# RoPE products taken straight from the projection's PSUM bank, with the sine product exchanged between the partition halves

## The edit

Instead of ScalarE's copy, VectorE reads the projection's PSUM bank twice with scalar_tensor_tensor instructions, each of which adds the bias and multiplies: one by the sine, one by the cosine. The sine product is what the two transfers move, and the sign of the sine table is swapped between its halves to fit. GpSimd waits for the transfers and adds. The products stand one slot earlier on VectorE than before, behind the V bias and ahead of `weights_high`, `reciprocals` and `negate`. The bank is released by the second product. `raw` becomes two rings of two buffers (cosine, sine), and `wt` becomes two tensors, the first of them one block shorter.

```diff
-SCORE_RING, TP_RING, RAW_RING, VRAW_RING, GU_RING, ACC_RING, Y_RING = 2, 2, 3, 1, 2, 4, 1
+SCORE_RING, TP_RING, SWP_RING, PART_RING, VRAW_RING, GU_RING, ACC_RING, Y_RING = 2, 2, 3, 2, 1, 2, 4, 1
...
-        wt = sb("wt", [P, 2, 2, TILES, 2 * P], F32R)
+        wt = [sb(f"wt{k}", [P, 2, TILES - 1 + k, 2 * P], F32R) for k in range(2)]
...
-        raw = sb("raw", [P, RAW_RING, HALF])
-        swp = sb("swp", [P, RAW_RING, HALF])
+        raw = sb("raw", [P, 2 * PART_RING, HALF])
+        swp = sb("swp", [P, SWP_RING, HALF])
...
             def swap(n, c):
-                sp.wait_ge(raw_ready, n + 1)
-                r = c % RAW_RING
+                sp.wait_ge(qk_lo, n + 1 if c == SWP_RING else n - c + SWP_RING)
+                take_waits(sp)
+                sp.wait_ge(parts_done, n + 1)
+                r, part = c % SWP_RING, PART_RING + c % PART_RING
                 for h in range(2):
-                    sp.dma_start(swp[64 * h:64 * h + 64, r, :], raw[64 - 64 * h:128 - 64 * h, r, :])\
+                    sp.dma_start(swp[64 * h:64 * h + 64, r, :], raw[64 - 64 * h:128 - 64 * h, part, :])\
                         .then_inc(swap_in[c], 16)
...
-                bank_user[0] = (raw_ready, n + 1)
+                bank_user[0] = (parts_done, n + 1)
...
-            def raw_out(n, c, head, bank=None):
-                act.wait_ge(pj_ready, n + 1)
-                act.wait_ge(qk_lo, n + 1 if c == RAW_RING else n - c + RAW_RING)
-                at = 2 * DH + 2 * (head % 2) + c % 2
-                nc.scalar.activation(raw[:, c % RAW_RING, :], mb[:, :] if bank is None else bank, ACT.Identity,
-                                     bias=bias_sb[:, head // 2 % 2, at:at + 1]).then_inc(raw_ready, 1)
...
-            def rotate_parts(heads, c):
-                dve.wait_ge(swap_in[c], heads * 32)
-                half = c // 2
-                cols, ring = slice(HALF * half, HALF * (half + 1)), c % RAW_RING
-                nc.vector.tensor_tensor(raw[:, ring, :], raw[:, ring, :], cos_t[:, cols], ALU.mult)
-                nc.vector.tensor_tensor(swp[:, ring, :], swp[:, ring, :], sin_t[:, cols], ALU.mult).then_inc(parts_done, 1)
+            def rotate_parts(n, c, head, bank=None):
+                dve.wait_ge(pj_ready, n + 1)
+                dve.wait_ge(rot_done, n + 1)
+                take_waits(dve)
+                at = 2 * DH + 2 * (head % 2) + c % 2
+                bias = bias_sb[:, head // 2 % 2, at:at + 1]
+                whole = mb[:, :] if bank is None else bank
+                cols, part = slice(HALF * (c // 2), HALF * (c // 2 + 1)), c % PART_RING
+                nc.vector.scalar_tensor_tensor(raw[:, PART_RING + part, :], whole, bias, sin_t[:, cols], ALU.add, ALU.mult)
+                nc.vector.scalar_tensor_tensor(raw[:, part, :], whole, bias, cos_t[:, cols], ALU.add, ALU.mult)\
+                    .then_inc(parts_done, 1)
...
                     v_bias(it * ITER_VP + n, pair % 2)
+                pj = pj_at(s - 1, last)
+                if pj:
+                    n, head, c = pj
+                    if c == 0 and head % 2 == 0:
+                        dve.wait_ge(bias_in[head // 2 % 2], it * 16 + 16 * (head // 4 + 1))
+                    rotate_parts(it * ITER_PJ + n, c, head)
                 ws = w_split_at(s)
...
                 if not (last and s + 1 >= SLOTS):
                     negate(s + 1, it)
-                pj = pj_at(s - 2, last)
-                if pj:
-                    n, head, c = pj
-                    rotate_parts(it * ITER_HEADS + head + 1, c)
...
-            def rotate_add(n, c):
-                pool.wait_ge(parts_done, n + 1)
-                ring = c % RAW_RING
-                nc.gpsimd.tensor_tensor(swp[:, ring, :], swp[:, ring, :], raw[:, ring, :], ALU.add).then_inc(rot_done, 1)
+            def rotate_add(heads, c):
+                pool.wait_ge(swap_in[c], heads * 32)
+                ring = c % SWP_RING
+                nc.gpsimd.tensor_tensor(swp[:, ring, :], swp[:, ring, :], raw[:, c % PART_RING, :], ALU.add).then_inc(rot_done, 1)
...
-        "rope_cos": np.concatenate([cos, cos]), "rope_sin": np.concatenate([-sin, sin]),
+        "rope_cos": np.concatenate([cos, cos]), "rope_sin": np.concatenate([sin, -sin]),
```

More of the change, by code:

```diff
@@ L162, in build @@
         h_hl = [x_[:, 1, 0:HT * HALF].rearrange("p (h n) -> p h n", h=HT) for x_ in (qk_flat, v_flat)]
-        dn_hl = [wt[:, 0, q, 1:1 + HT, :] for q in range(2)]
+        dn_hl = [wt[0][:, q, 1:1 + HT, :] for q in range(2)]
         raw_flat, swp_flat = [x_[:, :, :].rearrange("p a n -> p (a n)") for x_ in (raw, swp)]
@@ L200, in build @@
         pj_ready = sem("pj_ready")
-        raw_ready = sem("raw_ready")
         swap_in = [sem(f"swap_in{k}") for k in range(4)]
@@ L333, in slot @@
                     if chunk == 0:
-                        sp.wait_ge(raw_ready, it * ITER_PJ + 4 * (2 * k + 2))
+                        sp.wait_ge(parts_done, it * ITER_PJ + 4 * (2 * k + 2))
                         take_waits(sp)
@@ L352, in _ @@
                     if s == GU_LOAD_SLOT:
-                        sp.wait_ge(qk_lo, b * BATCH_PJ + BATCH_PJ + RAW_RING)
+                        sp.wait_ge(qk_lo, b * BATCH_PJ + BATCH_PJ + SWP_RING)
                         for n in range(GU_CHUNKS):
@@ L420, in scores @@
                 if i in (0, 4):
-                    pe.wait_ge(qk_lo, it * ITER_PJ + 4 * head + i // 2 + 2 + RAW_RING)
+                    pe.wait_ge(qk_lo, it * ITER_PJ + 4 * head + i // 2 + 2 + SWP_RING)
                 pe.wait_ge(negmax_ready, it * SLOTS + tile + 1)
@@ L454, in weigh_values @@
                                    [v_sb[:, head // 2 % 2, q, key, DH * (head % 2):DH * (head % 2 + 1)] for q in range(2)],
-                                   [wt[:, pr % 2, q, s, :] for q in range(2)], s == 0, s == 2 * p + 1)
+                                   [wt[pr % 2][:, q, s, :] for q in range(2)], s == 0, s == 2 * p + 1)
                 last.then_inc(z_ready, 1)
@@ L543, in _ @@
                 for tile in range(2):
-                    pe.wait_ge(raw_ready, b * BATCH_PJ + 2 * tile + 2)
+                    pe.wait_ge(parts_done, b * BATCH_PJ + 2 * tile + 2)
                     scores(tile, b * ITERS)
@@ L550, in _ @@
                     it = b * ITERS + g
-                    bank_user[0] = (raw_ready, it * ITER_PJ + pj_at(FIRST_SLOT - 1, False)[0] + 1)
+                    bank_user[0] = (parts_done, it * ITER_PJ + pj_at(FIRST_SLOT - 1, False)[0] + 1)
                     for s in range(FIRST_SLOT, FIRST_SLOT + SLOTS):
@@ L583, in _ @@
             act.sem_inc(sum_done, E_RING)
-            def raw_out(n, c, head, bank=None):
-                act.wait_ge(pj_ready, n + 1)
-                act.wait_ge(qk_lo, n + 1 if c == RAW_RING else n - c + RAW_RING)
-                at = 2 * DH + 2 * (head % 2) + c % 2
-                nc.scalar.activation(raw[:, c % RAW_RING, :], mb[:, :] if bank is None else bank, ACT.Identity,
-                                     bias=bias_sb[:, head // 2 % 2, at:at + 1]).then_inc(raw_ready, 1)
             def qk_high(n, c, ring):
-                act.wait_ge(rot_done, n + 1)
-                copy(qk[:, ring, c % 2, 0, HALF * (c // 2):HALF * (c // 2 + 1)], swp[:, c % RAW_RING, :]).then_inc(qk_hi, 1)
+                act.wait_ge(rot_done, n + 1 + PART_RING)
+                copy(qk[:, ring, c % 2, 0, HALF * (c // 2):HALF * (c // 2 + 1)], swp[:, c % SWP_RING, :]).then_inc(qk_hi, 1)
             def v_high(n, ring, unit):
@@ L631, in wt_high @@
                     act.wait_ge(tp_ready, it * ITER_CHUNKS + n + 1)
-                    copy(wt[:, tile // 2 % 2, 0, at:at + count, P * (i % 2):P * (i % 2 + 1)],
+                    copy(wt[tile // 2 % 2][:, 0, at:at + count, P * (i % 2):P * (i % 2 + 1)],
                          tp[:, n % TP_RING, 0:P * count].rearrange("p (j n) -> p j n", n=P)).then_inc(wt_hi, 1)
@@ L646, in slot @@
                     sums(s - 2, it)
-                pj = pj_at(s - 1, last)
-                if pj:
-                    n, head, c = pj
-                    if c == 0 and head % 2 == 0:
-                        act.wait_ge(bias_in[head // 2 % 2], it * 16 + 16 * (head // 4 + 1))
-                    raw_out(it * ITER_PJ + n, c, head)
                 if s >= 1 and not (last and s - 1 >= SLOTS):
@@ L683, in _ @@
             with act.Fori(0, BATCH) as b:
-                act.wait_ge(bias_in[0], b * (16 * PAIRS // 2) + 16)
-                for c in range(3):
-                    raw_out(b * BATCH_PJ + c, c, 0, first_qk_bank(c))
                 for c in range(2):
@@ L689, in _ @@
                     qk_high(b * BATCH_PJ + c, c, 0)
-                raw_out(b * BATCH_PJ + 3, 3, 0, first_qk_bank(3))
                 for tile in range(2):
@@ L855, in wt_low @@
                     dve.wait_ge(wt_hi, it * ITER_CHUNKS + n + 1)
-                    hi, lo = [wt[:, tile // 2 % 2, q, at:at + count, P * (i % 2):P * (i % 2 + 1)] for q in range(2)]
```

(17 more changed lines are left out.)

## The computation

```python
def _apply_rotary(x, cos, sin):
    x2 = x.reshape(B, S, H, D // 2, 2)
    xr, xi = (x2[..., 0], x2[..., 1])
    outr = xr * c - xi * s
    outi = xr * s + xi * c
    return jnp.stack([outr, outi], axis=-1).reshape(B, S, H, D)

# attention, on the layer norm of x
q = jnp.einsum('bpd,hde->bphe', resid_pre, W_Q) + b_Q      # K and V alike
q, k = _apply_rotary(q, cos, sin), _apply_rotary(k, cos, sin)
scores = jnp.einsum('bqhd,bkhd->bhqk', q, k) / ATTN_SCALE
scores = jnp.where(causal[None, None], scores, 0)
max_v = jnp.max(jnp.abs(scores), axis=-1, keepdims=True)
sgn = jnp.sign(scores)
attn_w = sgn * jnp.exp(sgn * scores - max_v)
attn = attn_w / (jnp.sum(jnp.abs(attn_w), axis=-1, keepdims=True) + 1e-06)
z = jnp.einsum('bkhd,bhqk->bqhd', v, attn)
out = jnp.einsum('bqhd,hdm->bqm', z, W_O) + b_O
# the block
x = x + attention(_layernorm(x))
x = x + _qlinear(silu(_qlinear(y, gate)) * _qlinear(y, up), down)   # y = _layernorm(x)
```

## Baseline

| | before |
|---|---|
| time, median of 3 runs | 2635.33 us (2627.47 to 2635.6) |
| span of the profiled execution (its own time is not listed apart from the runs above) | 2625.8 us |
| TensorE matmul, busy | 2262.9 us (86%) |
| VectorE, busy | 2304.7 us (88%) |
| ScalarE, busy | 1869.5 us (71%) |
| GpSimd, busy | 1755.2 us (67%) |
| mean granted TensorE clock, share of full speed | 0.969 |

### Its profile

How to read it: one execution, slowest core, us unless ns; L and a number is a source line. 1 busy time by engine, 2 the same in 40 slices (tenths; PEclk the granted TensorE clock), 3 DMA queues, 4 the chain that set the end, 5 groups by cost and what they waited for, 6 DMA issues and landing times.

```text
span 2625.8 us, 50199 instructions
## 1 busy us (share of the span) xinstructions
PE 2262.9 (86%) x14352; PEld 1972.9 (75%) x14352; DVE 2304.7 (88%) x5192; ACT 1869.5 (71%) x3907; POOL 1755.2 (67%) x1592
## 2 busy tenths in 40 slices
PE   5898888888788898898878888898797888888978
PEld 4777777777677777776767777777676777777767
DVE  7999999995799999999579999999858999999985
ACT  3777777773577777777357777777735777777773
POOL 3777777772577777776257777777526777777752
PEclk8999999998899999999989999999998999999989
DMA  3211122121221211122121111111202221111121
GB/s 114 51 47 46 49 53 51 43 65 41 54 51 48 52 47 45 50 51 59 39 64 48 46 49 49 50 49 44 72 26 64 51 52 47 46 47 51 47 65 33
DMA packets 83814, 135.13 MB, mean 51 GB/s; under 512 B 11936, under 2 KB 29984, under 8 KB 83488
## 3 DMA queue, kind: packets, MB, share of 16 engines
q1 hardware_dynamic: 83488, 131.29, 18.8%
HBM read 59.94 MB, written 4.19 MB: 24 GB/s over the span
## 4 chain that ended last, share of the span: by engine, by line
DVE 42%; PE 24%; issue 22%; POOL 5%; ACT 3%; DMA 2%; DVEq 1%; SPq 0%; ACTq 0%; POOLq 0%
PE zp L381 11%; DVE wt L740 7%; DVE e_sb L816 7%; PE sc L381 6%; DVE raw L781 6%; PE mb L381 5%; DVE acc L842 4%; DVE swp L782 4%; DVE v_sb L740 3%; DVE den L827 3%; POOL v_sb L1092 2%; DVE wqkv L740 2%; DVE zt L740 2%; DMA swp<-raw 2%; PE tp L440 2%
## 5 line engine op out<-in xcount | busy, mean ns | idle before, releaser
L1049 POOL TENSOR_TENSOR e_sb<-e_sb,sg 128x128 f32<-128x128 f32 (+7 forms) x512 | 730.3, 1426 | 217.4 <-ACT e_sb L613 217.1
L381 PE MATMUL zp<-wt,v_sb 128*128 128x256 f32 x3840 | 522.2, 289 | 69.0 <-DVE acc L842 66.0
L381 PE MATMUL sc<-qk 128*128 128x512 f32 (+2 forms) x2304 | 562.0, 371 | 19.0 <-DVE neg_max L822 9.2
L381 PEld LDWEIGHTS zp<-wt,v_sb 128*128 128x128 f32 x3840 | 495.1, 195 | 95.6 <-issue 81.2
L1037 POOL TENSOR_TENSOR swp<-swp,raw 128x512 f32<-128x512 f32 x256 | 334.9, 1308 | 217.4 <-DVE swp L782 217.4
L381 PEld LDWEIGHTS sc<-qk 128*128 128x128 f32 x2304 | 381.8, 192 | 74.7 <-issue 17.4
L1031 POOL TENSOR_TENSOR sg<-sg,mask_sb 128x128 bf16<-128x128 bf16 x512 | 309.2, 604 | 185.5 <-ACT sg L607 179.9
L816 DVE CUSTOM_DVE_ANT_0 e_sb<-sc,sg 128x128 f32<-128x128 f32 (+7 forms) x512 | 381.6, 745 | 58.4 <-POOL sg L1031 58.4
L440 PE MATMUL tp<-id_sb,e_sb 128*128 128x128 f32 x2304 | 361.1, 281 | 78.9 <-DVE wt L740 51.1
L613 ACT ACTIVATE e_sb<-e_sb,neg_max 128x128 f32<-128x128 f32 (+7 forms) x512 | 396.6, 775 | 36.0 <-DVE neg_max L822 18.9
L740 DVE TENSOR_TENSOR wt<-tp,wt 128x512 fp32r<-128x512 f32 (+3 forms) x768 | 399.0, 546 | 11.3 <-ACT wt L581 11.3
(11 more groups left out here) (75 smaller groups left out, 3268.6 us busy)
## 6 DMA issues: line engine op xcount, KB each, us to landing
swp<-raw SPq DMA_DIRECT2D x512, 128.0 KB, 2.3
w_stage<-w_attn SPq DMA_DIRECT2D x136, 256.0 KB, 3.2
e_sb<-x SPq DMA_DIRECT2D x5, 1024.0 KB, 5.5
bias_sb<-biases SPq DMA_DIRECT2D x34, 130.0 KB, 2.3
acc<-x SPq DMA_DIRECT2D x4, 1024.0 KB, 5.8
out<-acc SPq DMA_DIRECT2D x8, 512.0 KB, 3.2
swp<-w_gu SPq DMA_DIRECT2D x8, 352.0 KB, 3.3
raw<-w_gu SPq DMA_DIRECT2D x8, 352.0 KB, 5.4
```

The source lines that it names most:

```text
L381: last = nc.tensor.matmul(dst, stat[a], mov[c], start=start and n == 0, stop=stop and n == 2, skip_group_check=not check)
L1049: nc.gpsimd.tensor_tensor(e, e, sg_tile(tile), ALU.mult).then_inc(w_ready, 1)
```

## A guess before measuring

The prediction took VectorE to set the pace, busy 88% of the span. It cut 82 us from the chain, let ScalarE's relief roughly pay for longer waits, and reached 2635 - 80 = 2555 us, between 2485 and 2625.

## On the chip

Faster: a run takes 7.0% less time than it did.

The changed kernel takes 2448.02 us (median of 4 runs, 2447.13 to 2451.47) against 2634.16 us for the kernel before: a ratio of 0.930, 95% interval 0.929 to 0.932, or 186 us less. The profiled execution took 2447.13 us, its span is 2445.0 us.

A forecast was written before the change was run, and what follows sets the result against it.

The forecast's parts named there:

- VectorE's relief, 0.68 us x 256 = 174 us.: RoPE products on VectorE: a pair reading the PSUM bank takes 1.50 us instead of 2.18, freeing 174 us over 256 projections.
- Only the products' 10% of the chain counts, cut by 31%, so 82 us.: Old RoPE products: 6% + 4% of the span on the chain, about 263 us; cut by 31%, that saves 82 us.
- ScalarE's relief pays for the longer waits.: ScalarE loses its bias copy; this should roughly pay for growth of two waits, 18.9 and 10.4 us in total before.
- The exponent gets its maximum later, and the bank is released by VectorE.: Products ahead of the negated maximum delay the exponent about 1.5 us every second slot; VectorE instead of ScalarE releases the bank.
- Up to 125 us of the delay could reach the end, and 2670 us.: Slower case, chance 0.15: of 384 us maximum delay, some 125 us reach exponent, weights and transposes; about 2670 us.

## Review

### Why the forecast named the right direction and less than half the size

The forecast was 2555 us (2485 to 2625), faster; measured were 2448.0 us, 186 us less than before instead of 80 us. The main cause of the gain: VectorE paces this kernel, and two RoPE products per projection, which each read two SBUF operands, spent about 0.8 us of their 2.18 us waiting for a running GpSimd instruction. The few old products that met no GpSimd instruction lasted 0.68 us each. From the PSUM bank they take 0.74 us and don't wait: the shortest and the longest of 512 are 0.02 us apart. With GpSimd's largest group cut to one column the old, untouched products took 1.47 us a pair, and the change was then worth 36 us instead of 186 us.

- *VectorE's relief, 0.68 us x 256 = 174 us.* Right in size: the new pair took 1.48 us against 1.50 us forecast, and VectorE saved 179 us on the products. That the old length was in part a wait for GpSimd was not in the forecast; it took the new length from a row of the same form, which holds no such wait, and so got it right without the reason.
- *Only the products' 10% of the chain counts, cut by 31%, so 82 us.* This is the step that failed: the mis-sized term. The kernel gained 186 us, and the relief of 174 us that the forecast had just worked out would have come nearer. VectorE lost 212 us of busy time, 179 us of it on the products, and the span 181 us. The products were busy for 558 us, 21% of the span, and the chain named only half of it after them. In the stretch of before shown below the chain of waits gives the two products 0.96 + 0.43 us and lays 0.11 + 0.49 + 0.41 us between and behind them on "issue", while VectorE's timeline has both products running from 306.71 to 309.31 us without a gap:

```profile
306.79 0.96 DVE raw L781
307.75 0.11 issue
307.86 0.04 DVEq L814
307.90 0.49 issue
308.39 0.43 DVE swp L782
308.82 0.41 issue
309.23 0.68 DVE wt L740
```

  Over the whole span, worked out from the trace, the chain gives 245 us to the products' rows, and 127 us of what it calls "issue" lie in time in which a product ran. Even these 372 us, cut by 31%, make only 115 us: a share of the chain is the wrong price for time taken off an engine that paces. With the cosine product alone left out of the kernel before, VectorE's busy time fell by 208 us and the kernel's by 155 us, about three quarters, not the half or less that chain shares give.
- *ScalarE's relief pays for the longer waits.* Not needed: with an instruction of the same shape put back on ScalarE for every projection the changed kernel took 2449.6 us, as without.
- *The exponent gets its maximum later, and the bank is released by VectorE.* Both waits grew, and the kernel gained 186 us in spite of it. ScalarE's wait for the maximum rose from 18.9 to 103.2 us. The forecast's 10.4 us for the bank were a row of another wait, that for VectorE's copy of the V projection; TensorE's wait for the products to release the bank, which has no row before, became 33.4 us. What the two waits cost no run shows: with the products moved behind the maximum the wait for it stayed at 100.3 us and the kernel took 2573.5 us, 125 us more than the changed kernel. There 91 of VectorE's 117 us more stood in two groups that the move didn't touch, the denominators and the weights' copies, which began under a running GpSimd instruction oftener (181 against 149 of 256, and 64 against 36 of 102). So the place of the products matters by 125 us, in good part for a reason that the forecast didn't have.
- *Up to 125 us of the delay could reach the end, and 2670 us.* It did not come to that; how much of the delay reached the end is open.

So the 186 us are not the bank's alone. Behind the maximum, products on the bank (2573.5 us) were worth 39 us against products on an SBUF copy (2612.4 us), with a lower TensorE clock in the latter (0.953 against 0.970); the place ahead of the maximum gave a further 125 us, 81 us of which went with the denominators and the weights' copies when those were changed too. No run has SBUF products in the early place.

Some of the 186 us are not told apart. The kernel before without the cosine product has VectorE's busy time of the changed kernel (2096.6 against 2092.7 us) and is 30 us slower; VectorE waited there 89.2 us for GpSimd's masked signs, against 41.5 us, which fits GpSimd's masks being held up by VectorE's SBUF products (556 ns against 452 ns each), but no run isolates that. TensorE's matmuls, 14352 in both, were busy 49 us less after the change (2213.8 against 2262.9 us), at a mean granted clock of 0.975 against 0.969; how much of this is a cause and how much a result of the shorter time stays open.

That a VectorE instruction with two SBUF inputs and a GpSimd instruction that reads SBUF exclude each other for a whole instruction is what the Trainium skill says, "SBUF — State Buffer", section "Who interferes with whom". The trace agrees: 421 of the 427 old products that began while a GpSimd instruction ran ended 0.55 us after its end, and products with one operand in PSUM run beside GpSimd at 0.74 us.

### What to carry to other kernels

On an engine that paces, take an instruction's time from its rows and ask what it is without waiting: a busy row can contain a wait for another engine, the chain of waits may book it as "issue", and most of it comes back when it goes (here 181 us of 212 us, and 155 us of 208 us with one product left out). Compare the shortest rows of a group with its mean: the old products had 0.67 us against 1.18 and 1.00 us. Where VectorE and GpSimd work side by side, as here, let VectorE read a PSUM operand directly rather than an SBUF copy of it, and count what moving an instruction does to the rows of its neighbours. Here the same view also gave the next steps: single-column instructions for a 128x2 addition and the weights' copies on ScalarE brought the kernel to 2370.7 us.

### What the runs showed of the hardware that was not expected

- A 128x2 addition from SBUF to SBUF took 363 ns on average in the changed kernel and 528 ns with the products moved, where a 128x1 addition takes 141 ns. One of them, in the kernel before, with GpSimd's instruction in the same stretch of the timeline:

```profile
313.95 1.24 DVE L827 TENSOR_SCALAR den<-row_sum 128x2 f32<-128x2 f32 x1
...
313.40 1.76 POOL L1042 TENSOR_TENSOR qk<-swp,qk 128x512 fp32r<-128x512 f32 x1
```

  It has one tensor operand of two columns and still lasts until 315.19 us, when GpSimd's instruction has just ended (315.16 us). In that kernel all 176 of the 256 that began while a GpSimd instruction ran ended 0.02 to 0.03 us after it, and the 52 that met none took 0.15 to 0.17 us. The Trainium skill, "VectorE: DVE Perf Modes", section "What auto-detection actually checks", has a two-port mode for a single source and a destination in SBUF whose outermost non-unit dimensions are both even or equal. It would be open to the 128x2 form; that this mode is why the form waits no run here shows. What a run shows is that split into columns the addition took 141 + 140 ns and the kernel 46 us less.
- The exclusion holds GpSimd up as well: its 128x128 mask took 604 ns on average before and 452 ns after, with no edit to it. Each of the 234 masks of before during which an old product ended was itself done 0.28 to 0.30 us after that end.
